# Half of the attention scores copied by ScalarE and shifted on GpSimd

## What was changed

ScalarE copies heads 8 to 15 of the scores to a new SBUF tile as soon as both maxima of the batch are found, and GpSimd subtracts their maxima from that tile. VectorE goes on with heads 0 to 7 alone. PE waits for the copy, the maxima and VectorE's subtraction before it fills the score banks again, and for GpSimd's subtraction before it transposes heads 8 to 15. In ScalarE's order the copy of batch n+1 stands between the second and the third exponential of batch n; GpSimd's subtraction of batch n comes ahead of everything else that it does in that turn.

```diff
@@ -751,6 +751,7 @@
         va = s.sb("v_and_ones", [T, B, HEADS, 32])
         top = s.sb("row_max", [P, 2, HEADS])
         pr = s.sb("shifted_scores", [P, 2, HEADS, T])
+        taken = s.sb("scores_taken", [P, 2, 8, T])
         prT = s.sb("probs_transposed", [T, 4, GROUP, T])
         mixed = s.sb("mixed_turned", [P, 4, T])
         inv = s.sb("inverse_sum", [P, 2, HEADS])
@@ -761,7 +762,7 @@
         p_t = s.ps("p_scoresT", [P, 2, GROUP, T])
         p_o = s.ps("p_mixed", [P, 4, T])
         p_y = s.ps("p_shared", [P, 512])
-        names = ("ones_ready w_ready shared_filled shared_taken q_roped k_roped k_spread scores_ready found shifted turned exped mixed "
+        names = ("ones_ready w_ready shared_filled shared_taken q_roped k_roped k_spread scores_ready found half_taken shifted half_shifted turned exped mixed "
                  "mixed_taken inverted added")
         S = {n: s.sem(f"{name}_{n}") for n in names.split()}
         p_oT, p_out = p_y[0:C, 0:T], p_y[:, 0:dout]
@@ -839,6 +840,13 @@
                         pool.wait_ge(S["added"], 2 * n + 1)
                         pool.tensor_tensor(res_out[:, n], res_in[:, n], y[:, n % 2], ALU.add).then_inc(S["added"], 1)
 
+                def shift_taken(n):
+                    pool.wait_ge(S["half_taken"], n + 1)
+                    pool.wait_ge(S["found"], 2 * n + 2)
+                    wait(pool, S["turned"], 4 * (n - 1))
+                    pool.tensor_tensor(pr[:, n % 2, 8:16], taken[:, n % 2], bcast(top[:, n % 2, 8:16], 2, T),
+                                       ALU.subtract).then_inc(S["half_shifted"], 1)
+
                 if rope:
                     rotate("k", 0)
                     rotate("q", 0)
@@ -848,6 +856,7 @@
                 pool.memset(va[:, :, :, hd + 1:32], 0.0).then_inc(S["ones_ready"], 1)
                 for n in range(B):
                     g, k = divmod(n, GROUP)
+                    shift_taken(n)
                     if rope and g < GROUPS - 1 and k < 2:
                         rotate("kq"[k], g + 1)
                     if n + 2 < B:
@@ -871,7 +880,11 @@
                     last.then_inc(S["shared_filled"], 1)
 
                 def masks(n, half):
-                    wait(pe, S["shifted"], 2 * (n - 1) + half + 1)
+                    if half == 0:
+                        wait(pe, S["shifted"], n)
+                    else:
+                        wait(pe, S["half_taken"], n)
+                        wait(pe, S["found"], 2 * n)
                     for r in (2 * half, 2 * half + 1):
                         pe.matmul(p_s[:, r], K["ident_bf16"], bcast(K["causal_bf16"], 1, GROUP), start=True, stop=False)
 
@@ -883,7 +896,9 @@
                         pe.wait_ge(S["q_roped"], 2 * (n // GROUP) + 2)
                     else:
                         pe.wait_ge(S["shared_taken"], at[("q", n // GROUP)] + 1)
-                    wait(pe, S["shifted"], 2 * n)
+                    wait(pe, S["shifted"], n)
+                    wait(pe, S["half_taken"], n)
+                    wait(pe, S["found"], 2 * n)
                     for r in range(4):
                         rows = slice(32 * r, 32 * r + 32)
                         last = pe.matmul(p_s[:, r], qT[rows, n], kspread[rows, n % 2], start=not causal, stop=True)
@@ -891,7 +906,7 @@
 
                 def turn(n, r):
                     u = 4 * n + r
-                    pe.wait_ge(S["shifted"], 2 * n + r // 2 + 1)
+                    pe.wait_ge(S["shifted"] if r < 2 else S["half_shifted"], n + 1)
                     wait(pe, S["exped"], u - 1)
                     for h in range(GROUP):
                         last = pe.transpose(p_t[:, r % 2, h], pr[:, n % 2, GROUP * r + h], K["ident"])
@@ -960,16 +975,16 @@
             def _(dve):
                 def find_top(n, half):
                     dve.wait_ge(S["scores_ready"], n + 1)
+                    if half == 1:
+                        wait(dve, S["half_shifted"], n - 1)
                     dve.tensor_reduce(top[:, n % 2, 8 * half:8 * half + 8], p_s[:, 2 * half:2 * half + 2].rearrange("p r h k -> p (r h) k"),
                                       AX.X, ALU.max).then_inc(S["found"], 1)
 
-                def shift(n, half):
-                    dve.wait_ge(S["found"], 2 * n + half + 1)
-                    if half == 0:
-                        wait(dve, S["turned"], 4 * (n - 1))
-                    heads = slice(8 * half, 8 * half + 8)
-                    dve.tensor_tensor(pr[:, n % 2, heads], p_s[:, 2 * half:2 * half + 2].rearrange("p r h k -> p (r h) k"),
-                                      bcast(top[:, n % 2, heads], 2, T), ALU.subtract).then_inc(S["shifted"], 1)
+                def shift(n):
+                    dve.wait_ge(S["found"], 2 * n + 1)
+                    wait(dve, S["turned"], 4 * (n - 1))
+                    dve.tensor_tensor(pr[:, n % 2, 0:8], p_s[:, 0:2].rearrange("p r h k -> p (r h) k"),
+                                      bcast(top[:, n % 2, 0:8], 2, T), ALU.subtract).then_inc(S["shifted"], 1)
 
                 def normalise(n):
                     back = p_y[:].rearrange("p (h e) -> p h e", e=32)
@@ -982,8 +997,7 @@
                 for n in range(B):
                     find_top(n, 0)
                     find_top(n, 1)
-                    shift(n, 0)
-                    shift(n, 1)
+                    shift(n)
                     if n:
                         normalise(n - 1)
                 normalise(B - 1)
@@ -1022,13 +1036,21 @@
                     wait(act, S["shared_filled"], at[("back", n - 1)] + 1 if n else 0)
                     act.copy(mixed[:], p_o[:]).then_inc(S["mixed_taken"], 1)
 
+                def take_half(n):
+                    act.wait_ge(S["found"], 2 * n + 2)
+                    wait(act, S["half_shifted"], n - 1)
+                    act.copy(taken[:, n % 2], p_s[:, 2:4].rearrange("p r h k -> p (r h) k")).then_inc(S["half_taken"], 1)
+
                 for use in first:
                     take(*use)
+                take_half(0)
                 for n in range(B):
                     if n:
                         take_mixed(n - 1)
                     exponential(n, 0)
                     exponential(n, 1)
+                    if n + 1 < B:
+                        take_half(n + 1)
                     exponential(n, 2)
                     if n:
                         take_oT(n - 1)
```

## What the kernel has to compute

```python
    x = x + _L1_attn_ref(_layernorm(x, axis=-1), L1_attn_Wqkv, L1_attn_Wout, L1_attn_bout)
...
        Q = _rope(Q)
        K = _rope(K)
        scores = jnp.einsum('bhnd,bhmd->bhnm', Q, K) * scale
        causal = jnp.tril(jnp.ones((N, N), dtype=bool))
        scores = jnp.where(causal, scores, -jnp.inf)
        attn = jax.nn.softmax(scores, axis=-1)
        out = jnp.einsum('bhnm,bhmd->bhnd', attn, V)
        out = out.transpose(0, 2, 1, 3).reshape(B, N, D)
        return out @ Wout + bout
```

## The kernel as it stood

| what | value |
|---|---|
| time, median of 3 runs | 3257.93 us (3252.84 to 3259.51) |
| profiled execution, its time | 3261.06 us |
| span of that execution's trace | 3259.3 us |
| busy PE, DVE, ACT, POOL | 63%, 63%, 25%, 26% |
| row maxima, DVE, 128x1024 | 96 x 1220 ns |
| idle DVE before them, ended by the scores | 156.7 us |
| shifted scores, DVE, 128x1024 | 96 x 1215 ns |
| exponentials, ACT, 128x512 | 192 x 602 ns |

### One profiled run, no edit

How to read it: one execution, slowest core, us unless ns; L and a number is a source line. 1 busy time by engine, 2 the same in 40 slices (tenths; PEclk the granted TensorE clock), 3 DMA queues, 4 the chain that set the end, 5 groups by cost and what they waited for, 6 DMA issues and landing times. The chain is left out here.

```text
span 3259.3 us, 39079 instructions
## 1 busy us (share of the span) xinstructions
PE 2052.4 (63%) x12111; PEld 1551.3 (48%) x12111; DVE 2068.3 (63%) x6030; ACT 802.5 (25%) x1393; POOL 860.3 (26%) x726
## 2 busy tenths in 40 slices
PE   5858899686797648999672455555493325000698
PEld 3534488345685327989612344444361114000587
DVE  4744554344555995565524999999417993886454
ACT  3433432233233412111122111111124113011232
POOL 2213233331232731111102121212012862012233
PEclk9958989797898878898775555555595557555699
DMA  1000000000000000000000000000100001000101
GB/s 56 1 2 1 11 16 15 5 1 5 16 20 11 0 0 1 1 1 1 0 1 3 1 1 1 1 1 1 53 1 2 0 7 6 2 0 3 21 21 28
DMA packets 41986, 25.71 MB, mean 8 GB/s; under 512 B 13192, under 2 KB 40139, under 8 KB 41675
## 3 DMA queue, kind: packets, MB, share of 16 engines
q1 hardware_dynamic: 40560, 22.84, 3.1%
q10 hardware_dynamic: 1243, 0.63, 0.1%
HBM read 21.15 MB, written 1.05 MB: 7 GB/s over the span
## 5 line engine op out<-in xcount | busy, mean ns | idle before, releaser
L1628 POOL TENSOR_TENSOR x_residual<-x_residual,gated 128x512 f32<-128x512 f32 x112 | 147.4, 1316 | 346.3 <-DVE gated L1566 314.8
L1488 PEld LDWEIGHTS p_out<-w_out,hidden 128*128 128x128 f32 x1792 | 216.7, 192 | 11.7 <-issue 4.1
L1488 PE MATMUL p_out<-w_out,hidden 128*128 128x128 f32 x1792 | 217.4, 275 | 0.0
L963 DVE TENSOR_REDUCE row_max<-p_scores 128x8 f32<-128x1024 f32 x96 | 113.1, 1220 | 156.7 <-PE p_scores L889 156.7
L2497 PE MATMUL p_expanded<-context,path 77*128 77x128 f32 x32 | 7.2, 425 | 272.9 <-PEq L181 272.9
L1590 DVE SCALAR_TENSOR_TENSOR hidden<-p_mul,b_mul,activated 128x512 f32<-128x512 f32 x144 | 106.5, 750 | 94.4 <-ACT activated L1546 69.1
L634 DVE MATCH_REPLACE8 unsorted_rest<-sorted,unsorted_rest 128x77 f32<-128x77 f32 x768 | 160.5, 228 | 0.0
L1009 ACT ACTIVATE probs_transposed<-p_scoresT 128x512 f32<-128x512 f32 x192 | 110.3, 602 | 199.1 <-PE p_scoresT L897 199.1
L297 PE MATMUL ln_transposed<-constants,x_normed 128*128 128x128 f32 x224 | 51.0, 421 | 160.2 <-DVE x_normed L277 160.2
L627 DVE MAX8 sorted<-unsorted_rest 128x8 f32<-128x77 f32 x1024 | 149.3, 228 | 0.0
L1546 ACT ACTIVATE activated<-p_in,b_in 128x512 f32<-128x512 f32 x144 | 97.2, 687 | 179.9 <-PE p_in L201 168.9
(11 more groups left out here) (555 smaller groups left out, 5832.9 us busy)
## 6 DMA issues: line engine op xcount, KB each, us to landing
constants<-in_constants SPq DMA_DIRECT2D x1, 2407.0 KB
w_in_and_mul<-in_L_ffn_w SPq DMA_DIRECT2D x16, 128.0 KB, 2.2
w_in_and_mul<-in_L_ffn_W SPq DMA_DIRECT2D x16, 128.0 KB, 2.2
w_in<-in_L_ffn_w SPq DMA_DIRECT2D x8, 256.0 KB, 5.2
w_out<-in_L_ffn_w SPq DMA_DIRECT2D x8, 256.0 KB, 5.7
w_in_and_mul<-in_L_ffn_rw SPq DMA_DIRECT2D x16, 128.0 KB, 2.2
w_out<-in_L_ffn_w SPq DMA_DIRECT2D x8, 128.0 KB, 2.2
w_out<-in_L_ffn_Wo SPq DMA_DIRECT2D x8, 128.0 KB, 2.2
```

The costliest lines, as they stand in the source:

```text
L963: dve.tensor_reduce(top[:, n % 2, 8 * half:8 * half + 8], p_s[:, 2 * half:2 * half + 2].rearrange("p r h k -> p (r h) k"), AX.X, ALU.max). ...
L1488: last = pe.matmul(py[:, u % 2, t], hid[:, u % 2, c, t * P:(t + 1) * P], wo[:, e % 2, c], start=c == 0, stop=c == NC - 1)
L1628: pool.tensor_tensor(part, part, gated[:, u % 2], ALU.add).then_inc(S["added"], 1)
```

## Expected

The prediction took the chain of waits through ScalarE's new copy to bound the kernel: 9 x 2.6 + 6 x 2.1 = 36 us per stage, 108 us for three, 3258 + 108 = 3366 us, range 3335 to 3400 us.

## Measured

Run time went up by 4.9%.

The changed kernel takes 3418.75 us (median, 3413.20 to 3421.41) against 3258.51 us before: a ratio of 1.0493 with a 95% interval of 1.0475 to 1.0511, so it is 160 us slower. The range of the prediction, 3335 to 3400 us, does not hold it.

A forecast was written before the change was run, and what follows sets the result against it.

The forecast's parts named there:

- a ring: In each attention batch, ScalarE's copy waits for both maxima, so the third exponential starts about 1.08 us after the reductions end.
- The delay: oT copy and end of mixing 2.6 us later; per turn 2.6 us counts with a projection, 2.1 us without.
- 36 us for an attention: Growth of one stage: nine turns with a projection at 2.6 us plus six without at 2.1 us.
- The copy of the scores: ScalarE's added copy of 1024 elements between second and third exponential, estimated at 1.03 us from 512 and 256 KB-free element rows.
- 0.6 was added: In ScalarE's order, the oT copy starts 0.6 us after the third exponential, at 108.67 instead of 106.05.
- the signal: Estimated 0.05 us, within the 1.08 us from the end of the reductions to the third exponential's start.
- 1.63 was read: In the first attention before the change, PE ends the mixing 1.63 us after the oT copy began.
- VectorE's second subtraction: In each batch it runs beside PE's transposes, so taking it away was said to bound little.
- beside the ring: GpSimd's subtraction, about 2.1 us, adds nothing to the turn, as the exponential needing it waits for the copy anyway.

## Afterwards

### Why the prediction was right in direction and too low in size

**The main cause: the place of the copy in ScalarE's order.** The prediction said that the copy, standing between the second and third exponential and waiting for both maxima of the next batch, holds up the end of the mixing and so the next batch's transposes and scores, whose maxima the next copy waits for: a ring, a chain of waits that leads back to itself. This was right, and it is the main cause of the 160 us. With the copy moved behind the fourth exponential and the projected output, and nothing else changed, the first attention took 102.24 us between its first and last reductions instead of 148.56 (102.14 before), and the whole 3302.4 us, 116 us less. With the kernel before and only that wait in ScalarE's order, the whole took 3302.0 us, 43 us more than before.

**The delay was sized too large.** Per turn, from one batch's reductions to the next's, the prediction had 2.6 us where TensorE also projects the next group and 2.1 us where it does not, 36 us for an attention. At full clock, with TensorE's idle time filled by transposes of a constant, they are 2.13 us (7.06 to 9.19) and 1.56 us (6.21 to 7.77), 26.8 us in the first attention. The copy of the turned-back mix (oT), which TensorE waits for, began 3.79 us after the reductions instead of 1.41: 2.38 us later, not 2.6. The copy of the scores holds ScalarE for 0.91 us where 1.03 was estimated, and the third exponential for 0.49 us where 0.6 was added, although the rows of the kernel before already had 0.50 (105.55 to 106.05); the signal, put at 0.05 us without a row, took 0.04. The rest is that TensorE's work behind the oT copy takes less time when the other work is ready: from that copy's start to the end of the mixing 117.61 - 116.22 = 1.39 us with the gap filled, where 1.63 was read from the kernel before.

**The step that failed: TensorE's clock was left out.** The prediction kept every matmul at its old duration and so put the cost of TensorE's idle time at its length alone. The same delay that lengthens the turn leaves TensorE idle for up to 2.2 us in it, and the granted clock falls: eight transposes behind such a wait take 1.91 us in place of 1.09, and the clock of the first attention is 0.84 in place of 1.00. With twelve transposes of a constant put into that idle time the kernel took 3372.95 us, 46 us less, at a clock of 1.00 in the first attention; the three attentions gave back 49.8 us. That time is close to the 3366 us predicted, but by luck: the oversized delay made up for other costs. The Trainium skill, in "TensorE: Matmul & The Clock Gate", Part 1, says that the array's clock is gated by how busy TensorE has recently been; the runs here agree, as added matmuls raised the granted clock from 0.84 to 1.00 and made the kernel 46 us faster.

**A part that the change doesn't touch.** The prediction counted the three attentions alone. Layer 2's cross attention grew by 10.2 us, because VectorE's program was shorter ahead of it: its loop there stops for about 2 us between two neighbouring instructions in five of sixteen batches, 10.3 us in all. The profiled kernels with 48 VectorE instructions fewer take 568.4 to 569.1 us for that part, those with all of them 557.7 to 558.6 us. With one empty instruction per batch in VectorE's attention program the changed kernel took 3404.5 us and that part 558.1 us instead of 568.7. The Trainium skill, in "Runtime: NRT & Kernel Launch", Instruction fetch mechanics, says that a taken branch to a page not held makes the sequencer fetch it first; the five packets more on the instruction queue (53 against 48), as many as there are stops, are in line with it, but where the loop's code lies was not read.

**What held.** VectorE's second subtraction was indeed beside the path: with the copy moved behind the fourth exponential, its removal gained nothing in the first attention. GpSimd's subtraction, predicted at 2.1 us and to stay beside the ring, took 1.90 us and ended long before its use in the attention without rotation, except in its last batch (0.9 us). In the two with rotation this step was too simple: TensorE waited on that subtraction in 8 turns, 6.0 us in all. With the copy moved, those two attentions still stay 8.4 and 6.3 us longer than before; 7.3 of the 8.4 us stand in two turns of 16.94 us at a granted clock of 0.60, which before took 13.28 us at 0.92.

**The sum.** Of the 156.9 us between the profiled spans, 84.9 us stay between the first and last reductions of the three attentions when the idle time is filled (26.8, 28.4 and 29.8; in the two with rotation with the clock near that of before, 0.88 and 0.90), 49.8 us go with the filling, and 10.2 us are VectorE's loop in layer 2's cross attention. About 12 us were not taken apart; some 8.7 of them lie between the last reductions of the three attentions and the next layernorm.

### What to carry to other kernels

An engine that looks idle (ScalarE 25%) can still be the wrong place for a wait: in a fixed order everything behind it waits too, so follow the chain of waits from that wait back to itself, and put the new work where the engine is already done with what others need. A delay that leaves TensorE idle in every turn can cost more than its length, since the matmuls behind it may run at a lower clock (49.8 us in three attentions here); a sum of old durations leaves that cost out. After a change in code length, look for new stops in the loops of the untouched parts (10.2 us here).

### What was not expected of the hardware

With TensorE idle for up to 1.3 us per turn ahead of the output projection the granted clock of the first attention was 1.00, with up to 2.2 us it was 0.84, and one turn with the 2.2 us in it still ran wholly at full clock (7.78 us against 9.40). Matmuls that compute nothing, 1.47 us per batch, saved 46 us. With forty-eight empty VectorE instructions in three attentions the kernel took 14 us less, and a part some 1000 us later took 10.7 us less.
